# Second norm's columns by transposing transfers, router logits in another bank and step, last ranking later

### Which function is being tuned?

```python
h = concat([patch_embedding(x), hashed_ngram_embeddings(x_txt)], axis=1)      # (64, 229, 128)
h = h + gated_attention(layernorm(h))            # uv = silu(xn @ uv_w); relu(qk + w)^2; u * (k @ v) @ o_w
t = layernorm(h)                                 # the second norm: x2 below
shared = gelu(t @ sw1 + sb1) @ sw2 + sb2         # 2 experts, all tokens
top_v, top_i = top_k(softmax(t @ gate_w.T + gate_b), 2)
routed = sum over the two of top_v * (gelu(t @ rw1[top_i] + rb1) @ rw2[top_i] + rb2)
out = h + shared + routed
```

### What does the change do?

The columns of the second norm are no longer made by TensorE, ScalarE and VectorE. The row buffer already holds high and low fp16 halves (`rows_16`), and SyncE issues four transposing transfers a pair from it (`turn_x2`), each of 112 or 128 rows by 256 fp16 columns into `x2T16`. The chunks of an image change places (112 rows, then 117), and the columns of an image take 240 places instead of 229. The store of the columns comes a step later, the logits too: they are of pair i - 2, in the middle of TensorE's step, in `tr2_bank` behind the first norm's columns. VectorE takes their maxima ahead of the halves and the scores; `choose` moves from even steps to the odd step in which `rank` and `slots` follow. `halves_hi` moves ahead of the first projections on ScalarE. After the last pair, the last ranking is behind more of the shared experts' work, and the weights of the choices are computed after the shared experts' pair 2 instead of before it.

```diff
-CHUNKS = ((0, 117), (117, 112))
+CHUNKS = ((0, 112), (112, 117))
+IMG_COLS = CHUNKS[1][0] + P
+PAIR_COLS = 2 * IMG_COLS
+TURN_ROWS = (CHUNKS[0][1], P)
...
-            def store_x2(b, parity, buf):
+            def turn_x2(b, parity, buf):
+                if reaches(b, 2):
+                    sp.wait_ge(lg_done, b - 1)
+                    sp.wait_ge(t_out[parity], 8 * (b - parity))
                 sp.wait_ge(rows_ready, b + 1)
+                for img in range(2):
+                    for c, (at, _) in enumerate(CHUNKS):
+                        n, col = TURN_ROWS[c], img * IMG_COLS + at
+                        sp.dma_start(x2T16[:, parity, :, col:col + n], rows_16[0:n, buf, 2 * img + c, 0:2 * HID],
+                                     transpose=True).then_inc(x2_turned[parity], 16)
                 sp.dma_start(x2r_dram[b], rows_1st[:, buf]).then_inc(r_out[buf], 16)
-                sp.wait_ge(t_ready, b + 1)
+            def store_columns(b, parity):
+                sp.wait_ge(x2_turned[parity], 64 * (b // 2 + 1))
                 sp.dma_start(x2t_dram[b], x2T16[:, parity].bitcast(FP32).rearrange("p h n -> p (h n)")
                              ).then_inc(t_out[parity], 16)
...
-            def x2_low(b, parity):
-                dve.wait_ge(t_hi, b + 1)
-                dve.tensor_tensor(x2T16[:, parity, 1, :], tr2_bank[:, 0:PAIR_SEQ], x2T16[:, parity, 0, :],
-                                  ALU.subtract).then_inc(t_ready, 1)
...
             def step(i, p, j, q):          # VectorE
+                if exists(i - 2):
+                    top(i - 2, p)
+                if p == 1 and exists(i - 3):
+                    choose(j - 1)
                 if exists(i - 1):
-                    x2_low(i - 1, 1 - p)
+                    halves_low(i - 1, (q - 1) % 4)
                 for img in range(2):
                     if exists(i + 1):
                         scores(i + 1, img)
                 if exists(i + 2):
                     xnT_low(i + 2, p)
-                if exists(i - 1):
-                    top(i - 1, 1 - p)
-                if exists(i - 1):
-                    halves_low(i - 1, (q - 1) % 4)
-                if p == 0 and exists(i - 2):
-                    choose(j - 1)
...
-            def columns_hi(b, parity):
-                act.wait_ge(tr3_done, b + 1)
-                act.activation(x2T16[:, parity, 0, :], tr2_bank[:, 0:PAIR_SEQ], ACT.Copy).then_inc(t_hi, 1)
...
-            def x2_columns(b, buf):
-                pe.wait_ge(x2_ready, b + 1)
-                pe.wait_ge(xnT_ready, min(b + 3, PAIRS) if isinstance(b, int) else b + 3)
-                to_columns(x2_rows, tr3_done)
             def logits(b, parity):
-                pe.wait_ge(t_ready, b + 1)
-                pe.wait_ge(hT_ready, min(b + 5, PAIRS) if isinstance(b, int) else b + 5)
+                pe.wait_ge(x2_turned[parity], 64 * (b // 2 + 1))
+                pe.wait_ge(xnT_ready, min(b + 4, PAIRS))
...
                 if exists(i):              # TensorE's step
                     av(i, 1)
-                if exists(i - 1) and not drains(i):
-                    x2_columns(i - 1, (q - 1) % 4)
+                if exists(i - 2) and i != PAIRS - 2:
+                    logits(i - 2, p)
...
                 if p == 1 and exists(i - 3):
                     rank(j - 1)
-                if exists(i - 1):
-                    logits(i - 1, 1 - p)
...
             project(b, 0)                  # TensorE, behind the last step
-            x2_columns(b - 1, (b - 1) % ROW_BUFS)
             project(b, 1)
+            logits(b - 2, 1)
+            between(pe, 2)
             rank(GROUPS - 2)
+            between(pe, 3)
             logits(b - 1, 0)
-            between(pe, 2)
-            x2_columns(b, b % ROW_BUFS)
-            between(pe, 3)
+            between(pe, 4)
+            between(pe, 5)
+            between(pe, 6)
             logits(b, 1)
-            between(pe, 4)
+            between(pe, 7)
             rank(GROUPS - 1)
-            between(pe, 5)
+            between(pe, 8)
...
         def scalar(act):                   # ScalarE, behind the first stage
+            pair(2)
             act.wait_ge(centred, 2)
             act.activation(expd, expd, ACT.Exp).then_inc(exps, 1)
             for parity in range(2):
                 act.wait_ge(done.t_out[parity], 16 * PAIRS // 2)
             act.wait_ge(tags_up, 1)
             tag_rows(0, 0)
-            for i in range(2, EARLY_PAIRS):
+            for i in range(3, EARLY_PAIRS):
                 pair(i)
```

More of the change, by code:

```diff
@@ L80 @@
 TINY = 1e-30
-Done = namedtuple("Done", "t_out r_out centred exps tagged again_out scattered ws_done top_kept slots_up mid_ready sil t_ready routed lg_read w_late b2_up")
+Done = namedtuple("Done", "t_out r_out centred exps tagged again_out scattered ws_done top_kept slots_up mid_ready sil routed lg_read w_late b2_up")
 class Own:
@@ L286, in embed_and_attend @@
         uv_done, qk_done, av_done, o_done = sem("uv_done"), sem("qk_done"), sem("av_done"), sem("o_done")
-        tr3_done, lg_done = sem("tr3_done"), sem("lg_done")
+        lg_done = sem("lg_done")
+        x2_turned = [sem(f"x2_turned{n}") for n in range(2)]
         hT_ready, xn_ready, t_done, kern_ready = sem("hT_ready"), sem("xn_ready"), sem("t_done"), sem("kern_ready")
@@ L419, in sync @@
             step(PAIRS, 0, PAIRS // 2, 0)
+            step(PAIRS + 1, 1, PAIRS // 2, 1)
         def gpsimd(pool):
@@ L544, in step @@
                     return
-                if i < PAIRS and exists(i - 2):
-                    keep_top(i - 2)
+                if exists(i - 3):
+                    keep_top(i - 3)
                 if exists(i - 4):
                     scatter_rows(i - 4, j - 2, q)
-                if i >= PAIRS and exists(i - 2):
-                    keep_top(i - 2)
                 if text_ahead:
@@ L827, in step @@
                     xnT_low(i + 2, p)
-                if exists(i - 1):
-                    top(i - 1, 1 - p)
-                if exists(i - 1):
-                    halves_low(i - 1, (q - 1) % 4)
-                if p == 0 and exists(i - 2):
-                    choose(j - 1)
+                if p == 1 and exists(i - 3):
+                    slots(j - 1, (j - 1) % 2, 64 * ((j - 1) // 2))
                 if i == AGAIN_AT - 2:
@@ L1254, in step @@
                         rank(j - 1)
-                    logits(i - 1, 1 - p)
+                    else:
+                        logits(i - 2, p)
                     return
@@ L1352, in up @@
         w = slice(f * P, (f + 1) * P)
[L1353 to L1355 removed]
+        dst = dst.rearrange("p (i n) -> p i n", i=2)
+        hi, lo = (self.x_cols[:, parity, h, :].rearrange("p (i n) -> p i n", i=2)[:, :, 0:SEQ] for h in range(2))
+        pe.matmul(dst, self.w_hi[:, w], hi, start=True, stop=False)
+        pe.matmul(dst, self.w_hi[:, w], lo, start=False, stop=False)
+        pe.matmul(dst, self.w_lo[:, w], hi, start=False, stop=True).then_inc(self.up_done, 1)
     def gelu(self, act, k, f):
@@ L1680, in scalar @@
         def scalar(act):
-            act.wait_ge(centred, 2)
-            act.activation(expd, expd, ACT.Exp).then_inc(exps, 1)
-            for parity in range(2):
-                act.wait_ge(done.t_out[parity], 16 * PAIRS // 2)
             def tag_rows(n, b):
@@ L1700, in pair @@
                     if f % 4 == 2:
-                        for n in due(2 * i - 4 + f // 4):
-                            if n < PAIRS - AGAIN:
+                        for n in due(2 * i - 6 + f // 4):
+                            if 0 < n < PAIRS - AGAIN:
                                 tag_rows(n, n % ROWS_BUFS)
@@ L1706, in pair @@
                     early.load(act, i + 2, i % 2)
+            pair(2)
+            act.wait_ge(centred, 2)
+            act.activation(expd, expd, ACT.Exp).then_inc(exps, 1)
+            for parity in range(2):
+                act.wait_ge(done.t_out[parity], 16 * PAIRS // 2)
             act.wait_ge(tags_up, 1)
             tag_rows(0, 0)
-            for i in range(2, EARLY_PAIRS):
+            for i in range(3, EARLY_PAIRS):
                 pair(i)
@@ L1791, in pair @@
                 vector_pair(dve, i, parity)
-            for j in range(2):
-                early.split(dve, 1, 1, j)
+            early.split(dve, 1, 1, NJ - 1)
+            pair(2, 0)
             dve.wait_ge(done.top_kept, PAIRS)
@@ L1797, in vector @@
                               ALU.subtract).then_inc(centred, 1)
-            for j in range(2, NJ):
-                early.split(dve, 1, 1, j)
             dve.wait_ge(exps, 2)
             dve.tensor_copy(tag_2nd[:, 4 * AGAIN:, 1], expd[:, 4 * AGAIN:, 1]).then_inc(tags_up, 1)
-            pair(2, 0)
             after(dve.reduce_sum(weight_1st[:, :], expd, axis=AXX))
@@ L1885, in vector, with tensor_pair @@
             add_y(PAIRS - 1)
-        def tensor_pair(pe, i, parity):
-            for f in range(NG):
+        def tensor_pair(pe, i, parity, parts=range(NG)):
```

(18 more changed lines are left out.)

112 lines of the change are left out of this document (47 added, 65 removed).

### What does the profiler show before the change?

How to read it: one execution, slowest core, us unless ns; L and a number is a source line. 1 busy time by engine, 2 the same in 40 slices (tenths; PEclk the granted TensorE clock), 3 DMA queues, 4 the chain that set the end, 5 groups by cost and what they waited for, 6 DMA issues and landing times.

```text
span 1203.7 us, 31970 instructions
## 1 busy us (share of the span) xinstructions
PE 1158.8 (96%) x9446; PEld 874.6 (73%) x9446; DVE 972.5 (81%) x2516; ACT 806.5 (67%) x1867; POOL 844.1 (70%) x808
## 2 busy tenths in 40 slices
PE   7999999999999999979989999999999999999998
PEld 4777777777777777845545559999999999965555
DVE  5788998888888888888967777777777777779997
ACT  2566666666765666746545547777777777768887
POOL 5446776666677777678877846777777777776664
PEclk9999999999999999989999999999999999999999
DMA  7233444444444442234344324454444554549998
GB/s 216 71 122 118 126 122 136 135 136 126 129 138 143 134 136 83 88 101 102 105 119 130 98 47 99 98 98 100 92 97 99 92 97 90 92 86 198 207 194 171
DMA packets 208055, 143.51 MB, mean 119 GB/s; under 512 B 119036, under 2 KB 186745, under 8 KB 207892
## 3 DMA queue, kind: packets, MB, share of 16 engines
q1 hardware_dynamic: 166868, 93.93, 31.0%
q0 software_dynamic: 36992, 40.97, 15.8%
q10 hardware_dynamic: 4032, 6.57, 2.2%
HBM read 70.38 MB, written 55.96 MB: 105 GB/s over the span
## 4 chain that ended last, share of the span: by engine, by line
POOL 39%; issue 25%; PE 24%; DVE 4%; ACT 3%; DMA 2%; SPq 1%; POOLq 0%; ACTq 0%; DVEq 0%
POOL y_dram L1645 9%; POOL slots_dram L490 9%; POOL slots_dram L1634 6%; POOL rstd L531 4%; POOL rstd L537 3%; POOL slots_dram L500 3%; PE bank L1929 2%; PE bank L1953 2%; PE bank L1952 2%; PE bank L1954 2%; PE bank L1931 2%; PE bank L1930 2%; POOL emb L460 2%; PE bank L1394 2%; PE bank L1396 2%
## 5 line engine op out<-in xcount | busy, mean ns | idle before, releaser
L1645 POOL DMA_INDIRECT y_dram<-y_sb,y_row x244 | 268.7, 1101 | 92.8 <-issue 73.5
L1728 ACT ACTIVATE gel_all<-bank,b 128x256 f32<-128x256 f32 x488 | 191.8, 475 | 36.6 <-PE bank L1931 33.9
L1361 ACT ACTIVATE gel_all<-bank,b 128x458 f32<-128x458 f32 x256 | 154.9, 640 | 91.1 <-PE bank L1355 63.5
L1952 PE MATMUL bank<-w_part_hi,hid_all 128*128 x976 | 170.6, 219 | 0.0
L1954 PE MATMUL bank<-w_part_hi,hid_all 128*128 x976 | 169.7, 219 | 0.0
L1953 PE MATMUL bank<-w_part_lo,hid_all 128*128 x976 | 169.7, 219 | 0.0
L1850 DVE CAST hid_all<-gel_all 128x1024 f16<-128x1024 f32 x122 | 85.2, 698 | 93.6 <-ACT gel_all L1728 93.6
L490 POOL DMA_INDIRECT slots_dram<-row_bufs,slot_1st x128 | 131.9, 1031 | 40.6 <-issue 38.2
L1852 DVE TENSOR_TENSOR hid_all<-gel_all,hid_all 128x1024 f16<-128x1024 f32 x122 | 149.5, 1226 | 4.2
L1372 DVE TENSOR_TENSOR hid_all<-gel_all,hid_all 128x916 f16<-128x916 f32 x128 | 142.4, 1113 | 4.4
L1634 POOL DMA_INDIRECT slots_dram<-row_bufs,slot_2nd x96 | 119.4, 1243 | 29.9 <-issue 28.7
(11 more groups left out here) (193 smaller groups left out, 3003.3 us busy)
## 6 DMA issues: line engine op xcount, KB each, us to landing
xin<-in_xmain SPq DMA_DIRECT2D x32, 771.8 KB
x2r_dram<-row_bufs SPq DMA_DIRECT2D x32, 260.0 KB, 2.1
x2t_dram<-x2T SPq DMA_DIRECT2D x32, 229.0 KB, 2.9
x_cols<-x2t_dram ACTq DMA_DIRECT2D x28, 229.0 KB
row_bufs<-x2r_dram SPq DMA_DIRECT2D x24, 260.0 KB, 2.9
stage<-in_ffn_w SPq DMA_DIRECT2D x20, 256.0 KB
xin<-in_xrest SPq DMA_DIRECT2D x32, 128.6 KB
y_dram<-y_sb,y_row POOLq DMA_INDIRECT x244
```

Source lines behind the costliest of these rows:

```text
L1361: act.activation(self.gel[:, f // 2 % 2, f % 2, :], self.up_dst(k, f), ACT.Gelu, bias=self.b1[:, f:f + 1]).then_inc(self.gel_ready, 1)
L1645: pool.indirect_dma_start(out=y_dram, in_=y_sb[:, s, c, :], in_offset=None, out_offset=bass.IndirectOffsetOnAxis(ap=y_row[:, s, c:c + 1], ...
L1728: act.activation(gel[:, s8 % 2, f, :], up_bank[s8 % 2][half][:, (f % 2) * TILE:(f % 2 + 1) * TILE], ACT.Gelu, bias=of_expert(b1, SHARED * ...
L1952: pe.matmul(part, h_hi, w2_hi, start=False, stop=False)
```

### What were the times without the change?

| | us |
|---|---|
| median of 3 runs | 1212.78 (1212.64 to 1215.49) |
| profiled execution, own time | 1205.45 |
| its span in the trace | 1203.7 |
| TensorE matmul busy | 1158.8 (96%) |
| VectorE busy | 972.5 (81%) |
| ScalarE busy | 806.5 (67%) |
| GpSimd busy | 844.1 (70%) |

### What was predicted before the run?

TensorE, busy 97.52 of 100 us, was taken to set the first stage's pace. From 1212.8 us, 19.5 off for that stage, 6 added for late scatters and 3.5 off for filled idle time gave about 1196 us, range 1184 to 1209.

### Faster or slower?

New time over old: 0.9877, so faster.

The changed kernel took 1195.18 us (median of 4 runs, 1191.01 to 1197.49) beside 1212.71 us of the kernel before; the recorded ratio is 0.9877, 95% interval 0.9848 to 0.9907, so 11 to 18 us are gone. (The two medians alone divide to 0.9855, which lies within the interval; all that follows goes by the recorded ratio.) The forecast was 1196 us. The profiled executions are 11.2 us apart (spans 1203.7 and 1192.5 us); the one of the kernel before took 1205.45 us, 7 us less than its median, so the loss behind the first stage that is read from the two traces can be some us too large.

What follows compares the result with a forecast made beforehand.

Steps and rivals of the forecast that it cites:

- Both terms: First stage: 19.5 us less; end of the stage: 6 us given back against 3.5 us of idle time filled.
- the 0.67 us counted: First stage, saved each step: 0.57 us of TensorE's transposes plus 0.1 us of waits, over some 30 steps.
- the order as 0.1 us: First stage: waits that the logits and columns tied into each step go too, 0.1 us a step.
- Neither takes over the pace: First stage: ScalarE loses 0.553 us and VectorE 0.625 us a step, so neither sets the pace instead of TensorE.
- I expect no stall: SyncE's queue, first stage: four transposing transfers, 4.9 us at most, fit in a 15 us step.
- nearly a step of slack: First stage: the logits have nearly a step, of 15 us, to spare for the transposing transfers.
- the named way to a slower kernel: Transfers queue behind SyncE's patches; TensorE waits 1 us beyond the saving; with late scatters about 1230 us; slower: chance 0.11.
- the late scatters: Behind the first stage: second choices' 96 scatters begin behind shared pair 2 and end last, 4 to 8 us given back.
- the filled gaps: End of first stage: more shared work put where TensorE idles half of 530 to 540 us, 2 to 5 us filled.

### Why was the prediction right in its number, and where its reasons were not?

**The main cause.** The change makes the first stage faster by 22.3 us (the last attention pass of VectorE starts at 495.4 instead of 517.7 us), since a step takes 14.90 instead of 15.74 us. The granted clock is 1.00 there in both kernels. Neither the work taken out (0.20 us a step when it was left out in the old order) nor the new order (0.28 us a step with the work kept) makes this alone; both together bring 0.84 us. Behind the first stage a part is given back, and 11 to 18 us remain in the whole.

**The number was near partly by luck.** The prediction took 19.5 us off for the first stage and gave 2.5 us back at the end. The stage gave 22.3 us, and the end took back 11.1 us in the two profiled executions, 4 to 11 us by the interval of the ratio. Both terms were too small, with opposite effects on the sum.

**What held the step was misread.** The prediction argued that TensorE sets the pace, being busy 97.5 of 100 us, and that the four transposes taken from it, 0.57 us, come off each step. With three of them (0.42 us) left out of the kernel before, the step lost 0.14 us and the kernel 0.3%; with four put back into the changed kernel, the step grew by 0.16 us. This is the step of the argument that failed: about a third of TensorE's time showed in the step, not all of it. That the 0.67 us counted came near the 0.84 us measured was luck. TensorE's busy share was the same, 97.6%, in the kernel with the shorter step, and with the longer VectorE work its share fell to 94.2% of 300 us while the step grew. So the busy time of TensorE has slack in it that it doesn't show; that this comes from matmuls whose modelled ends overlap their successors is likely, but no run shows it. The Trainium skill warns of the number too (Perfetto Trace Analysis, opening note: matmul busy time "is a bad metric, because matmuls are pipelined"); these runs agree, with 0.57 us of transposes added at 97.6% busy and 0.16 us of it seen.

**It is the removal and the order together.** The work taken out of the old order gave 0.20 us a step (ratio 0.9951); the new order with the work kept gave 0.28 us (ratio 0.9981, whose interval reaches 1.0004); both give 0.84. Put another way, the removed work is worth 0.20 us in the old order and 0.56 us in the new one (15.46 to 14.90 us), where the other bank and the transfers come with it. The prediction had counted the order as 0.1 us. In the old order VectorE waits at the end of each step for the logits (10.8 us in 300) and for the scores (8.6), and time taken out of its passes turns into more of these waits (11.5 and 14.6). In the new order those waits are gone, and time taken out comes off the step. Which single loop of waits holds the old or the new step wasn't isolated. In the changed kernel TensorE's 0.57 us put back cost 0.16, ScalarE's 0.55 nothing and GpSimd's 1.0 cost 0.2, and VectorE has the least slack: 0.63 us and a semaphore cost 0.37 us, about 11 us in all. With the three passes back at once the cost was 0.36 us, that of VectorE's alone. They were put back beside the first norm's columns and not in the place from which they had been taken, so these are prices of that place.

**"Neither takes over the pace"**, said of VectorE and ScalarE, was half right. ScalarE's pass is worth nothing. VectorE's is worth more than TensorE's transposes.

**"I expect no stall" of the transposing transfers** held: the changed kernel shows no wait of the logits worth naming (0.2 us at TensorE in the whole stage). But "nearly a step of slack" was too generous. From the first issue to the logits there are 10.4 us, 5 to 6 of them used for issuing; with the set done twice the kernel took 1275.06 us. So the named way to a slower kernel was real and near, by the time that a second set needs on SyncE's queue. Its price was wrong as written: 1 us more a step than is saved, over 30 steps, and the late scatters give about 1245 us, not 1230.

**The end of the stage** went the way that was argued and cost more. The prediction said that the scatters would end last and put the net loss at 2.5 us. TensorE is through with the shared pairs 23.4 us earlier than before (692.7 instead of 716.1 us), so nothing of the first stage's gain is lost on TensorE up to there. The scatters are only 14.0 us earlier (the last starts at 689.4 instead of 703.4 us), because from the last attention pass to the first scatter it takes 45.2 us instead of 38.3. In the kernel before, TensorE went from its shared work to the routed tiles without a wait, 12.8 us after the last scatter started; in the changed kernel it waits 3.4 us for the first tile's tags (the small records that go with its rows, loaded only behind the scatters) and starts 7.0 us after it. With that wait it waits for tags 8.4 us in 9 times, against none before, and the routed tiles take 347.0 instead of 338.9 us. That is where the gain falls from 23.4 to 11.7 us; that the loads have too little lead is the reading of it, and every kernel run with this end shows such waits (4.1 to 13.0 us), against at most 2.5 us with the old end. With the old order at the end it takes 43.7 us to the first scatter, the last scatter starts at 681.6 instead of 689.4 us, the routed tiles begin 15.3 us after it, the waits for tags fall to 2.2 us and the tiles take 342.4 us. That kernel is likely 0.3% faster (ratio 0.9846), though the intervals overlap, and the filled gaps were then worth less than the late end of the scatters. Why even the old order needs 43.7 us is not settled: with the logits a step later in the kernel before, the columns still by the engines, it was 40.9 us (512.0 to 552.9), so a part may lie in that step.

### What carries over to other kernels?

A matmul engine at 97% busy isn't proof that it sets the pace: read the length of the step, over the same pairs in every kernel, and put the disputed work back on one engine at a time before giving the gain to one of them. In a software pipeline that hands work round four engines, taking work away and moving the wait that ends a step can each be worth a third or less of what both bring. Where logits, or anything else, move into a bank that a later matmul group writes, their reader has to move ahead too: left behind the scores, it made TensorE wait 1.6 us in each step, and the step was 1.4 us longer. A gain in front of a second engine's long queue of work has to reach that queue too: here the scatters moved 14.0 us where TensorE moved 23.4, and the difference came back as waits.

### What was not expected of the hardware?

The transposing transfers take more of the transfer engines' time for their bytes than the mix of plain ones, and they go in small packets. On the hardware queue, 150 to 450 us (packets, MB, share of 16 engines), first before, then changed:

```profile
q1 hardware_dynamic: 17709, 31.96, 35.9%
```

```profile
q1 hardware_dynamic: 39540, 37.61, 45.2%
```

5.65 MB more took 9.3% more of the engines' time, 1.65% for 1 MB, against 1.12% for 1 MB in the kernel before, with 21,800 more packets. In the trace's packet records the changed kernel has 19,418 packets of 256 bytes in this stretch that the kernel before has not: 4.97 MB in 7.7% of the engines' time, 1.55% for 1 MB (packets of 4 bytes, of which there are 2,592 more, not counted). But plain packets of 512 bytes cost about the same there, 1.59% for 1 MB before and 1.44% in the changed kernel, while those of 6,272 bytes cost 1.12 to 1.16%. The Trainium skill (Advanced Engine Details and Errata, X-Bar Transpose (TRN2)) has transposing transfers as fast as regular ones, or about 90% of a plain copy. Against the mix of plain transfers this trace gives about two thirds, and against plain packets of a size near theirs no loss that it shows, for SBUF to SBUF transfers of 112 or 128 rows by 256 fp16 columns. Each transfer also holds SyncE's queue for 1.2 us, whatever its size here: 1.247 us in the median for 56 or 64 KB, and 1.227 us for the 128 KB of a routed tile. So it is the number of transfers, four a pair, more than their bytes that holds the queue for 5 to 6 us a pair.
